# The mixing matrix masked by GpSimd instead of by TensorE, and the carried products behind the next tile's exponents

## The diff under test

The table `neg` and the two identity products of the exponents are gone. A table `tri` of ones and zeros is kept instead, and GpSimd multiplies the whole mixing matrix by it in place (`masked`), between the normalisation of the tile before and the spread of decays for the tile after. TensorE's `products` waits for GpSimd. The order of work also changes: the carried products move to the next step behind the exponents; `inputs` waits for t1_done only ahead of its second half; `chunk_states` goes ahead of `lin`; and VectorE's `sums` goes ahead of `rest_of_s`.

```diff
-        neg = [sb(f"neg_{d}", [P, M, CH], BF16) for d in "fb"]
+        tri = sb("tri", [P, 2, CH])
...
+            def masked(g):
+                pool.wait_ge(m_done, g.count())
+                pool.tensor_tensor(Mm, Mm, tri[:].unsqueeze(2).to_broadcast([P, 2, M, CH]), ALU.mult).then_inc(mm_done, 1)
...
                     params(g.back(-1))
                 if z:
                     normed(z)
+                if g:
+                    masked(g)
                 if g and known(g) != NT - 1:
                     spread(g.back(-1))
...
+                if g:
+                    sums(g)
                 if t:
                     rest_of_s(t)
-                if g:
-                    sums(g)
...
                 pe.wait_ge(t2_done, g.back(1).count(2))
-                pe.wait_ge(t1_done, g.back(1).count())
                 passes = ((0, 0), (0, 1), (1, 0))
                 for k in range(2):
+                    if k == 1:
+                        pe.wait_ge(t1_done, g.back(1).count())
...
-                    mm(out, ident_h[:], neg[d][:].rearrange("p m t -> p (m t)"), start=d == 0, stop=False, skip_group_check=True)
-                    mm(out, mask[:], am[d][:, 0].rearrange("p m t -> p (m t)"), start=False, stop=False, skip_group_check=True)
+                    mm(out, mask[:], am[d][:, 0].rearrange("p m t -> p (m t)"), start=d == 0, stop=False, skip_group_check=True)
...
             def products(g):
                 pe.wait_ge(bw_done, g.count())
-                pe.wait_ge(m_done, g.count())
+                pe.wait_ge(mm_done, g.count())
...
                 if g:
                     exponents(g)
+                if z:
+                    carried(z)
+                if g:
                     inputs(g)
...
                     pointwise(t, 1)
-                    lin(t)
...
                 if g:
                     chunk_states(g)
+                if t:
+                    lin(t)
...
-                if g:
-                    carried(g)
```

More of the change, by code:

```diff
@@ L366, in program @@
         m_done = sem("m_done")
+        mm_done = sem("mm_done")
         st_done = sem("st_done")
@@ L920, in _ @@
                     link(dve.tensor_copy(upto[d][k * CH:(k + 1) * CH, :], mask[k * CH:(k + 1) * CH, k * CH:(k + 1) * CH]))
-                link(dve.tensor_scalar(neg[d][:], upto[d][:].unsqueeze(1).to_broadcast([P, M, CH]), -1.0, 1e30, ALU.add, ALU.mult))
+                link(dve.tensor_copy(tri[:, d, :], upto[d][:]))
             dve.tensor_tensor(wtok[:, :, 0:DI], inw[:, :, 64:128], cw[:, :, 0:64], ALU.mult).then_inc(vprep, 1)
```

## The computation

```python
def step(h, inp):
    dA_t, dtx_t, B_t, C_t = inp
    h = dA_t[:, :, None, None] * h + dtx_t[..., None] * B_t[:, None, None, :]
    y = jnp.einsum('bhpn,bn->bhp', h, C_t)
    return (h, y)
h0 = jnp.zeros((b, NH, HD, DS), u.dtype)
_, ys = lax.scan(step, h0, (...))
y = jnp.moveaxis(ys, 0, 1) + D[None, None, :, None] * xh
y = y.reshape(b, l, DI)
y = y * jax.nn.silu(z)
y = y * lax.rsqrt(jnp.mean(y * y, -1, keepdims=True) + 1e-05) * norm_w
```

## Baseline

| | before |
|---|---|
| median of 3 runs | 6770.54 us |
| profiled execution | 6756.68 us, its span 6754.9 us |
| busy, whole span: TensorE (PE), weight loads (PEld), VectorE (DVE), ScalarE (ACT), GpSimd (POOL) | 5743.2, 3197.6, 4610.0, 3576.7, 2390.1 us |
| L1395 TensorE, mask table, each of two per tile | 285 and 276 ns, x255 each |
| L1396, L1397 TensorE, sums of log decays, each of four per tile | 277 ns |
| L1430 TensorE, 32 carried products of a tile | 0.69 us together |
| L1329 TensorE, the two of lin | 1.10 us together |
| L813, L1044: ScalarE and VectorE on the result of fc | 384 and 425 ns |
| L834, L819 ScalarE, exponential and Bs of a tile | a table load of 1283 ns ahead of each; activations of 597 and 687 ns |

### Its profile

How to read it: one execution, slowest core, us unless ns; L and a number is a source line. 1 busy time by engine, 2 the same in 40 slices (tenths; PEclk the granted TensorE clock), 3 DMA queues, 4 the chain that set the end, 5 groups by cost and what they waited for, 6 DMA issues and landing times.

```text
span 6754.9 us, 242918 instructions
## 1 busy us (share of the span) xinstructions
PE 5743.2 (85%) x89252; PEld 3197.6 (47%) x89252; DVE 4610.0 (68%) x8970; ACT 3576.7 (53%) x5626; POOL 2390.1 (35%) x3353
## 2 busy tenths in 40 slices
PE   8999999967599879969969978996996996998666
PEld 3444444433255445535535545554553554555222
DVE  4555555535588868868868877886886887666433
ACT  4555555523366556646646655664664664443455
POOL 0000000000066545636636545654563663554000
PEclk9999999988799999989989989998998998999888
DMA  7999999967566556646646645664664664555999
GB/s 282 333 335 333 336 333 335 334 224 171 121 175 174 154 140 176 175 119 177 176 117 177 174 137 156 173 170 121 177 177 117 177 175 141 172 171 157 372 427 413
DMA packets 851837, 1435.81 MB, mean 213 GB/s; under 512 B 106384, under 2 KB 550640, under 8 KB 792944
## 3 DMA queue, kind: packets, MB, share of 16 engines
q1 hardware_dynamic: 851440, 1430.90, 66.1%
HBM read 865.37 MB, written 565.19 MB: 212 GB/s over the span
## 4 chain that ended last, share of the span: by engine, by line
PE 49%; DVE 12%; DMA 8%; issue 6%; ACT 2%; SPq 1%; POOL 1%; DVEq 0%; ACTq 0%; POOLq 0%
PE bank L1360 6%; PE bank L1369 5%; DVE arena L1116 4%; PE bank L1316 4%; DMA result<-arena 4%; PE bank L1313 3%; PE bank L1320 3%; PE bank L1314 3%; PE bank L1329 3%; PE bank L1318 3%; DMA arena<-in_x 2%; PE bank L1408 2%; PE bank L1385 2%; PE bank L1420 2%; DMA arena<-y_spill 2%
## 5 line engine op out<-in xcount | busy, mean ns | idle before, releaser
L1262 PE MATMUL bank<-arena 32*128 32x512 f16 x15360 | 880.4, 375 | 19.6 <-DVE arena L966 10.6
L1033 DVE SCALAR_TENSOR_TENSOR bank<-arena,dww,bank 128x512 f32<-128x512 f32 x1024 | 763.0, 745 | 35.1 <-ACT bank L798 35.1
L1033 DVE SCALAR_TENSOR_TENSOR arena<-arena,dww 128x512 f32<-128x512 f32 x768 | 773.3, 1007 | 0.0
L806 ACT ACTIVATE arena<-arena,dwb 128x512 f32<-128x512 f32 x256 | 184.8, 722 | 1103.7 <-DVE arena L1038 1103.7
L974 DVE TENSOR_SCALAR arena<-bank 128x512 f32<-128x512 f32 x512 | 329.7, 686 | 643.1 <-PE bank L1262 643.1
L698 POOL TENSOR_TENSOR arena<-arena 128x512 f32<-128x512 f32 x256 | 325.4, 1271 | 1090.7 <-DVE arena L1128 1090.7
L1116 DVE SCALAR_TENSOR_TENSOR arena<-arena,bank 128x64 f32<-128x64 f32 x2048 | 574.5, 281 | 188.5 <-PE bank L1408 123.7
L706 POOL TENSOR_TENSOR rs<-ssq,minus_half 128x8 f32<-128x8 f32 x256 | 518.9, 2027 | 471.7 <-DVE ssq L1142 471.7
L1262 PEld LDWEIGHTS bank<-arena 32*128 32x128 f16 x15360 | 370.9, 91 | 516.7 <-issue 108.2
L758 ACT ACTIVATE arena<-bank 128x512 f32<-128x512 f32 x512 | 276.5, 591 | 526.1 <-PE bank L1262 526.1
L658 POOL MEMSET arena<- 128x780 f32 x2 | 1.5, 749 | 1403.8 <-SPq L511 1403.8
(11 more groups left out here) (226 smaller groups left out, 12376.7 us busy)
## 6 DMA issues: line engine op xcount, KB each, us to landing
stack_spill<-arena SPq DMA_DIRECT2D x256, 1024.0 KB, 4.0
arena<-stack_spill SPq DMA_DIRECT2D x257, 512.0 KB
arena<-s_spill SPq DMA_DIRECT2D x1024, 128.0 KB, 3.4
arena<-stack_spill SPq DMA_DIRECT2D x514, 192.0 KB
arena<-y_spill SPq DMA_DIRECT2D x72, 1024.0 KB, 9.7
arena<-center_spill SPq DMA_DIRECT2D x257, 256.0 KB
arena<-in_x SPq DMA_DIRECT2D x257, 256.0 KB
arena<-in_x_planes SPq DMA_DIRECT2D x128, 512.0 KB, 5.2
```

What stands on the lines that cost most here:

```text
L1033: dve.scalar_tensor_tensor(rows(acc_odd) if j == 7 else sum_j, block_source(u, j), dww[:, j:j + 1], sum_j, ALU.mult, ALU.add).then_inc(dw_ ...
L1262: ins = mm(bank[r][:], tw[g, j * TG:j * TG + 4 * MB], xx[g, bs, XB + COFF[j]:XB + COFF[j] + W], start=n == 0, stop=n == len(work) - 1)
```

## Forecast, written ahead of the run

VectorE was taken to bound the step: 13.72 us of work plus about 0.8 us of gaps, 14.5 us, taken as 14.65. Saving 0.75 us over 224 steps gives 168 us, hence 6600 us, between 6535 and 6690.

## Measured

The edit saved 2.4% of the run time.

The changed kernel took 6606.18 us, the median of four runs (6598.26 to 6608.34), against 6769.7 us before. The ratio is 0.9758, with a 95% interval from 0.9741 to 0.9775: 2.4% faster, 163.5 us. Its profiled execution has a span of 6596.5 us against 6754.9.

The account below looks back on a forecast made before the run.

Parts of the forecast that it names:

- The end of a step: From the end of fc to inputs, 2.4 us run over ScalarE's copy, VectorE's rest of s, sums and carried scaling.
- Half of inputs, 0.75 us, leaves the chain: At TensorE's inputs, 0.75 of 1.49 us no longer waits for t1_done; the whole step falls to 14.65 us.
- The last batch gives 5 us: In the last batch, which has the scan alone, the change may give 5 us.
- VectorE's 0.96 us of idle time ahead of the state chain goes: On VectorE before the state chain, chunk states coming 1.0 us earlier, ahead of lin, remove 0.96 us of idle time.
- the step is set by VectorE's 13.72 us of work and gaps: After the change, VectorE's 13.72 us plus about 0.8 us of gaps set the step, 14.5 us; TensorE comes to the same.
- The two mask products save about 0.2 us: On TensorE, in the exponents, dropping the two mask products saves about 0.2 us.
- GpSimd's mask is ready about 1 us before TensorE wants it: On GpSimd, the added mask operation takes 1.0 to 1.5 us and ends about 1 us before products wants it.
- the prediction's way to a slower kernel: At GpSimd's mask, a late matrix and slowed VectorE cost 1 us a step beyond the gain: 6830 us; slower 0.07.

## Afterwards

### Why the prediction was right

The forecast was 6600 us in a range from 6535 to 6690, and 6606.18 us were measured. The main cause of the outcome is the order of work at the end of a step, and the mask's move is no part of it. Two pieces of that order have a price of their own. Splitting TensorE's wait for the carried part, so that the first half of inputs runs beside it, gave 86.7 us when it was put into the kernel before by itself (6680.9 against 6767.6 us), and taking it alone out of the changed kernel left 80.3 of the 163.5 us. The other is the state chain's and the sums' earlier place: the chunk states ahead of lin with the sums ahead of the rest of s gave 76.6 us on the kernel before. The move of the mask to GpSimd gave nothing: 6773.9 against 6771.2 us by itself. The whole new order with the mask left on TensorE gained 194.3 us, more than these two added, so that 31 us are due to the parts together or to the carried products' place behind the exponents; that was not told apart.

The total came closer than its terms: one term was too large and one too small, and about 29 us of pauses, which nobody forecast, lie in the measured time.

Point by point:

- *The end of a step is a chain over ScalarE's copy, VectorE's rest of s, sums and carried part, in which TensorE has little to do.* Right. It is 2.4 us in the trace before, from the end of fc to inputs, and splitting the wait inside it gave 86.7 us by itself.
- *Half of inputs, 0.75 us, leaves the chain, and with the earlier states a step of 15.4 us becomes one of 14.65; times 224, 168 us.* The step became 14.78 us from 15.46, so 0.68 us, and seven batches gave 145 us. This term was 23 us too large. A usual step, without the pause in one of each batch, did come down to 14.65 us; the interval with the pause took 130.3 us in the seven batches, 28 more than seven usual steps, and a batch has only 31 such intervals, as the one from its last tile to the next batch's first (about 78 us) got no shorter.
- *The last batch gives 5 us.* It gave 23 us: 449.5 instead of 472.2 us. This was the worst-sized term, and by luck it made up for most of the one above. With the wait for the carried part again ahead of all of inputs this batch took 472.5 us, so it hangs on the split wait; 0.73 us in each of 31 steps is 23.
- *VectorE's 0.96 us of idle time ahead of the state chain goes.* The idle time went (123.7 us in the run before, 4.2 after), but the idle time was not the price: with the chunk states early alone only 28 us came off, and VectorE's wait for ScalarE's copy rose from 52.3 to 143.2 us over 2900 us of the trace. With the sums ahead of that wait the two together gave 76.6 us. Undone alone in the changed kernel, the early states cost 0.12 us in a usual step.
- *After the change the step is set by VectorE's 13.72 us of work and gaps, and TensorE alone comes to the same.* This step failed, though its number came close. The measured bound is a ring of two steps (a loop of waits that closes after two steps), 29.52 us: 12.3 on TensorE, 7.3 over ScalarE with both of its table loads, 9.9 over VectorE. VectorE is busy for 27.23 of the 29.52 us, 13.6 a step as forecast, but it waits 1.27 us of them for ScalarE's squares ahead of the norm. Without that wait its work and all its gaps come to 28.25 us, 14.1 a step: 0.5 us of gaps, not 0.8, and 0.6 us a step in which it waits for another engine. TensorE is busy for 28.89 us, but the ring runs over the two other engines for 17.2 of the 29.52. That it is not TensorE's own work that sets the step shows in the mask: back on TensorE, two products more, a usual step took 14.67 us against 14.65.
- *The two mask products save about 0.2 us.* They save nothing in either order of work. With the mask on TensorE and the rest of the change in place the kernel took 6576.9 us, 29 us less than with it on GpSimd; the difference is the pause in one step of each batch, told below.
- *GpSimd's mask is ready about 1 us before TensorE wants it.* It took 1.27 us, inside the estimate, but was ready only 0.12 us ahead in one step and 0.64 us in the next, and the spread behind it came late at times:

The timeline after (start us, us, engine, line):

```profile
3006.11 1.04 POOL L713 TENSOR_TENSOR arena<-arena,rs 128x512 f32<-128x512 f32 x1
...
3007.12 1.28 POOL L698 TENSOR_TENSOR arena<-arena,tri 128x512 f32<-128x512 f32 x1
...
3008.52 1.15 PE L1427 MATMUL bank<-arena 64*64 64x64 f32 x32
3009.36 1.04 POOL L693 TENSOR_TENSOR arena<-upto_b,par_hb 128x512 f16<-128x512 f16 x1
...
3010.45 0.10 PEld L1403 LDWEIGHTS bank<-arena,mask_lt_h 128*128 128x128 f16 x1 [0.17 <-POOL arena L693]
```

The mask (L698) ends at 3008.40 and the products (L1427) start at 3008.52. The spread (L693) ends at 3010.40, and the second half of the exponents waits for it. The waits for the spread are not new: 54.7 us in 22 times on TensorE over the run, against 50.0 us in 15 before. Nothing in the trace waited for the mask itself, in any of its 256 times. So the prediction's way to a slower kernel, a masked matrix that comes late with VectorE slowed beside it (6830 us), was 0.1 us away in that step and did not come; VectorE's busy time even fell, from 4610.0 to 4572.5 us.

### What to carry to other kernels

Look for the wait that a stage needs only for its second half, and put it there: here one moved line was worth 1.3%. Undo each part of a change alone and also do it alone: parts that shorten the same ring hide each other. Here four of five parts cost at most 9 us of the total when undone alone, and still the parts other than the split wait held half of the gain. Compare usual steps beside totals: two of those four did cost 0.12 us a step, 25 us in all, and a pause that went away with the same edit hid it. Before a step time is put down to the busiest engine, follow the chain for two steps; it can run through an engine that is busy for two thirds of the time.

### What the runs showed of the hardware

One step near the end of each batch, the 28th interval between carried parts, took 16.4 to 20.6 us after, and 14.5 us in all seven batches with the mask on TensorE: 130.3 against 101.5 us. These 29 us are the difference between those two kernels (6606.2 and 6576.9 us). In it TensorE stands still inside one group of small matmuls, with no releaser in the profile, for 1.8 to 3.2 us, 18.0 us in the seven batches. The timeline, and windows of that place (us, busy PE, PEld, DVE, ACT, POOL, clock, DMA share, GB/s):

```profile
3330.85 0.69 PE L1393 MATMUL bank<-arena 64*64 64x64 f32 x11 [3.16 <-issue]
```

```profile
3317.00:3327.50 10.50, 10.14 (x145) 6.06 (x144) 9.61 (x20) 9.17 (x15) 7.54 (x12) 1.00 0.45 99
3327.69:3330.85 3.16, 0.00 (x2) 0.00 (x1) 2.33 (x5) 0.46 (x1) 2.59 (x2) 0.82 1.03 358
3330.85:3337.00 6.15, 6.15 (x21) 3.23 (x20) 2.04 (x3) 0.72 (x1) 4.50 (x8) 0.54 0.53 150
3337.00:3345.00 8.00, 7.83 (x144) 4.98 (x143) 7.01 (x16) 5.10 (x9) 1.91 (x2) 1.00 0.34 70
```

After the 3.16 us in which TensorE stood idle the granted clock is 0.54 for the next 6.15 us, near the level of 1.2 GHz, so here the pause costs twice. In the seven batches the clock over the same time behind the pause was 1.00, 1.00, 0.54, and 0.72 four times. During the pause the DMA engines are full (share 1.03, 358 GB/s). That is not enough to cause it: with the mask on TensorE they were as full at the same place of the same batch, and TensorE did not stop:

```profile
3322.32:3326.32 4.00, 4.00 (x59) 2.50 (x62) 3.88 (x7) 0.87 (x2) 3.02 (x2) 1.00 1.07 373
```

That TensorE's instructions came late behind that traffic would fit, but no run tested it, and the cause is open. It is not GpSimd's mask as such: with the sums behind the rest of s, and the mask on GpSimd, this step took 14.8 us in all seven batches. With the carried products ahead of the exponents it took 15.8 to 17.2 us, and with lin ahead of the chunk states 19.2 in one batch and 14.6 in six. So the differences of up to 30 us between the kernels that have the split wait and all or most of the new order are in large part such pauses.

Two of ScalarE's table loads, 1.28 us each, lie in the two-step ring. The timeline after:

```profile
2997.73 1.28 ACT L841 ACT_TABLE_LOAD   x1
2999.02 0.60 ACT L841 ACTIVATE arena<-bank 128x512 f32<-128x512 f32 x1
2999.64 1.28 ACT L826 ACT_TABLE_LOAD   x1
```

The activation starts 0.01 us after the load has ended, so a switch costs 1.28 us here. The Trainium skill, "ScalarE: Activation LUTs", section "What ACT_TABLE_LOAD costs", puts the load at about 1283 ns, with which the trace agrees (mean 1283 ns over 248 loads), and adds about 1380 ns of drain to every switch, which these rows do not show; the measurement decides.
